# Rank products and exponential of the second expert part placed ahead of its first rows; eight places for scaled row pairs

### What does this kernel compute?

```python
x = x + 0.5 * _L0_ffn_ref(_layernorm(x), gate_w, w_gate, w_up, w_down)   # "f1"
x = x + _L0_attn_ref(_layernorm(x), Wq, Wkv_down, Wk_up, Wv_up, Wo)      # 8 heads of 64
x = x + 0.5 * _L0_ffn_ref(_layernorm(x), gate_w, w_gate, w_up, w_down)   # "f2"

def _L0_ffn_ref(x, gate_w, w_gate, w_up, w_down):
    logits = x @ gate_w.T                    # 8 experts
    sel = argmax(logits); rw = sigmoid(max(logits))
    for e in range(8):
        xs = x * (rw * (sel == e))[:, None]
        g, u = xs @ w_gate[e].T, xs @ w_up[e].T      # 128 inner features
        out = out + u * silu(g) @ w_down[e].T
```

### What does the change do?

In f2 the exponential moves ahead of the first three scaled rows on ScalarE, and the rank products ahead of the first two turns on PE. In f1 the eight scaled pairs of the first half get a place each: four in `rows_store`, two in `row_pairs`, and `latent_next` and `latent_now`; the waits for a place go, on ScalarE and on GpSimd. The third fold on PE waits only for the first fold's copies, the logits after it wait for the second's, and one pair of column copies on ScalarE goes ahead of two other steps. The variance of the late half in f2 is computed in six instructions in place of nine.

```diff
+        PLACES = [rows_store[:, k, :] for k in range(RING)] + [row_pairs[:, k, :] for k in range(2)] + \
+                 [latents[:, :, :].rearrange("p k n -> p (k n)") for latents in (latent_next, latent_now)]
+
+        def row_place(n):
+
+            return PLACES[n] if n < AHEAD_PAIRS else PLACES[n % RING]
...
             pe_fold(pe, 1)
             pe_fold(pe, 2)
+            pe.wait_ge(sem("fold_copied"), 4)
             logits_of(4)
...
+            columns(6)
             act_hot_id(act, 0)
             act_fold(act, 3)
-            columns(6)
             columns(7)
...
+            if g == "b":
+                nc.vector.tensor_tensor(total, half[:, :, 1], half[:, :, 4], ALU.add)
+                link(nc.vector.tensor_tensor(diff, half[:, :, 1], half[:, :, 4], ALU.subtract))
+                nc.vector.tensor_tensor(var, half[:, :, 2], half[:, :, 5], ALU.add)
+                link(nc.vector.tensor_tensor(diff, diff, diff, ALU.mult))
+                link(nc.vector.tensor_scalar(var, var, 1.0 / D, EPS, ALU.mult, ALU.add))
+                link(nc.vector.scalar_tensor_tensor(by_side, diff, 0.25, var, ALU.mult, ALU.add))
+                return
...
                 act.wait_ge(sem("scale_late"), 2 * (n // AHEAD_PAIRS) + 2)
-                if n >= RING:
+                if n >= AHEAD_PAIRS:
                     sent, count = rows_sent(n - RING)
                     act.wait_ge(sent, count)
-            nc.scalar.activation(rows_store[:, n % RING, j * D:(j + 1) * D], x_tile(t), ACT.Identity,
+            nc.scalar.activation(row_place(n)[:, j * D:(j + 1) * D], x_tile(t), ACT.Identity,
...
             for n in range(1, AHEAD_PAIRS, 2):
-                if n >= RING:
-                    sent, count = rows_sent(n - RING)
-                    pool.wait_ge(sent, count)
                 for j in range(2):
                     t = 2 * n + j
-                    nc.gpsimd.tensor_scalar(rows_store[:, n % RING, j * D:(j + 1) * D], x_tile(t),
+                    nc.gpsimd.tensor_scalar(row_place(n)[:, j * D:(j + 1) * D], x_tile(t),
...
             elif p >= 2:
-                pe.wait_ge(sem("fold_copied"), 2 * p)
+                pe.wait_ge(sem("fold_copied"), 2 if p == 2 else 2 * p)
...
+            if tag == "f2":
+                pe_ranks_late(pe, "b", NT - AHEAD)
             turn(0, 0)
             turn(1, 1)
-            if tag == "f2":
-                pe_ranks_late(pe, "b", NT - AHEAD)
             expert_tiles(pe, tag, tile)
...
             if tag == "f2":
+                act_exp_top_late(act, "b", AHEAD, NT)
                 for t in range(3):
                     scale_in(t, t)
-                act_exp_top_late(act, "b", AHEAD, NT)
                 copy_in(0, 0)
```

More of the change, by code:

```diff
@@ L762, in sp_scaled_rows @@
                 sp.dma_start(scaled_x[n // AHEAD_PAIRS][row:row + 2 * P, :].rearrange("(j p) d -> p j d", j=2),
-                             rows_store[:, n % RING, :].rearrange("p (j d) -> p j d", j=2)) \
+                             row_place(n).rearrange("p (j d) -> p j d", j=2)) \
                     .then_inc(rows_sent(n)[0], 16)
```

### What does the profiler show before the change?

The page is one execution under the profiler, slowest core; times in us unless marked ns, Lnnn a source line. Parts: engine busy times, 40 slices in busy tenths (PEclk is TensorE's granted clock), DMA queues, the critical chain, the costliest instruction groups (busy, mean ns, idle before and its releaser), DMA issues.

```text
span 1044.4 us, 14828 instructions
## 1 busy us (share of the span) xinstructions
PE 950.0 (91%) x5084; PEld 523.5 (50%) x5084; DVE 707.2 (68%) x1194; ACT 464.0 (44%) x767; POOL 701.3 (67%) x410
## 2 busy tenths in 40 slices
PE   5699875999899989999998999999999999996995
PEld 4488632444444554444446444444554444465884
DVE  5775687577778766677775477677665778666663
ACT  3484323544443344454442544444334444524662
POOL 1555620899889547767870777777547789984775
PEclk9899976999999999999999999999999999998998
DMA  9376620212212100000001000000100030016441
GB/s 332 127 210 169 171 91 17 67 41 53 67 16 77 71 1 1 1 1 1 1 1 71 1 1 1 1 1 1 71 1 1 2 122 1 1 47 180 142 141 54
DMA packets 41687, 61.52 MB, mean 59 GB/s; under 512 B 7114, under 2 KB 35278, under 8 KB 40592
## 3 DMA queue, kind: packets, MB, share of 16 engines
q1 hardware_dynamic: 23616, 31.26, 9.0%
q0 software_dynamic: 9024, 18.69, 7.0%
q10 hardware_dynamic: 8976, 10.63, 2.9%
HBM read 28.28 MB, written 26.64 MB: 53 GB/s over the span
## 4 chain that ended last, share of the span: by engine, by line
PE 66%; DVE 21%; POOL 5%; DMA 2%; issue 2%; ACT 2%; POOLq 0%; ACTq 0%; DVEq 0%; SPq 0%
PE ps_o L1385 15%; PE ps L1372 11%; DVE maxes L1185 10%; PE ps L1179 8%; PE ps L847 8%; DVE rows_store L1748 6%; PE ps_x L1159 5%; PE ps_o L865 3%; POOL arena_b L1852 3%; PE ps_x L1407 3%; PE ps L1536 2%; PE ps L831 2%; POOL sorted_x L1071 1%; PE ps_x L691 1%; PE ps_x L1251 1%
## 5 line engine op out<-in xcount | busy, mean ns | idle before, releaser
L1185 DVE TENSOR_REDUCE maxes<-ps 128x2 f32<-128x1024 f32 x256 | 310.6, 1217 | 188.3 <-PE ps L1179 187.7
L1852 POOL TENSOR_TENSOR arena_b<-arena_b 128x1024 f32<-128x1024 f32 x112 | 272.8, 2436 | 172.0 <-PE ps_o L1385 147.6
L1852 POOL TENSOR_TENSOR arena_b<-arena_b,hot_store 128x1024 f32<-128x1024 f32 x108 | 263.6, 2441 | 59.5 <-PE ps_o L1385 38.7
L1372 PE MATMUL ps<-q_split,keys_now 64*128 64x512 f32 x1536 | 206.0, 393 | 0.0
L1621 ACT ACTIVATE arena_b<-ps 128x1024 f32<-128x1024 f32 x144 | 143.2, 1023 | 100.5 <-PE ps L1372 100.5
L1372 PEld LDWEIGHTS ps<-q_split,keys_now 64*128 64x128 f32 x1536 | 145.9, 186 | 33.2 <-ACT arena_b L1621 1.6
L1385 PE MATMUL ps_o<-arena_b,latent_now 128*64 128x512 f32 x576 | 146.7, 606 | 0.4 <-ACT arena_b L1621 0.4
L1621 ACT ACTIVATE hot_store<-ps 128x1024 f32<-128x1024 f32 x112 | 111.9, 1022 | 57.9 <-PE ps L1372 57.9
L1748 DVE RECIPROCAL rows_store<-rows_store 128x256 f32<-128x256 f32 (+1 forms) x72 | 112.6, 1565 | 10.9 <-ACT rows_store L1632 10.9
L1385 PE MATMUL ps_o<-hot_store,latent_now 128*64 128x512 f32 x448 | 112.2, 603 | 0.0
L1179 PE MATMUL ps<-keys_max_now,q_split 64*128 64x512 f32 x384 | 94.0, 485 | 8.0 <-DVE maxes L1185 7.3
(11 more groups left out here) (286 smaller groups left out, 1136.7 us busy)
## 6 DMA issues: line engine op xcount, KB each, us to landing
sorted_y<-arena_b ACTq DMA_DIRECT2D x46, 128.0 KB, 2.3
x_res<-sorted_x SPq DMA_DIRECT2D x32, 130.0 KB, 2.6
x_res<-x_in SPq DMA_DIRECT2D x4, 1024.0 KB, 13.6
scaled_x<-rows_store SPq DMA_DIRECT2D x16, 256.0 KB, 2.9
keys_now<-keys_next SPq DMA_DIRECT2D x4, 1024.0 KB, 4.5
sorted_x<-blank SPq DMA_DIRECT2D x2, 1560.0 KB, 6.3
sorted_x<-blank SPq DMA_DIRECT2D x2, 1430.0 KB, 5.9
arena_a<-w_gu SPq DMA_DIRECT2D x1, 2048.0 KB, 15.5
```

Source lines behind the costliest of these rows:

```text
L1185: nc.vector.tensor_reduce(maxes[:, 2 * m:2 * m + 2], bank[:, :, :], AX_X, ALU.max) \
L1372: last = nc.tensor.matmul(ps_s[n % 2][:, a, :], keys_now[h, key, k], query[h, p, q], start=False, stop=(kt >= KT - STRIDE and query is q_h ...
L1852: nc.gpsimd.tensor_tensor(t, t, prob(k, kt).rearrange("p a n -> p (a n)"), ALU.add) \
```

### How fast was the old version?

| | us |
|---|---|
| median of 3 runs (lowest, highest) | 1046.69 (1045.47, 1046.92) |
| the profiled execution's own time | 1046.71 |
| its span in the trace | 1044.4 |
| PE busy | 950.0 (91%) |
| DVE (VectorE) busy | 707.2 (68%) |
| POOL (GpSimd) busy | 701.3 (67%) |
| ACT (ScalarE) busy | 464.0 (44%) |
| token list of the first half written (DVE, line 491) | ends at 35.09 |
| last product of the late logits (PE, line 2004) | ends at 944.37 |

### Did it help?

The edit hardly moved the run time (-0.37%).

The changed kernel takes 1042.19 us (median of 7 runs, 1041.8 to 1044.36) against 1046.04 us for the kernel before (median of 7 runs, 1044.68 to 1046.92): ratio 0.9963, 95% interval 0.9953 to 0.9973, which is 3.9 us less, with 2.8 to 4.9 us inside the interval. Its profiled execution has a span of 1039.9 us against 1044.4 us, 4.5 us less.

What follows compares the result with a forecast made beforehand. The prediction took the tensor engine (PE) to set the pace through both expert parts. It summed 1046.7 - 1.7 (first part) - 1.0 (second part) = 1044.0 us, range 1042.3 to 1046.2 us.

Steps and rivals of the forecast that it cites:

- PE sets the pace through both expert parts: Both expert parts: the tensor engine sets the pace, so the change can act only where each part fills.
- The slot steps end 3 us sooner: Second part: moving the exponential too ends them about 3 us sooner, no longer holding the first gated product, some 0.6 us late.
- 1.0 us on the whole second part: Second part: gain counted for the sooner first gate-up and gated products together, 1.0 us.
- Moved rank products free 0.7 to 1.0 us: Second part: 17 rank products moved into PE's 6.72 us of waiting cost nothing, freeing the first gate-up product by 0.7 to 1.0 us.
- First part, 1.7 us: First part: eight places end GpSimd's wait; at most 2.2 us won at the second copy, about 0.5 us taken back, 1.7 us kept.
- the 0.5 us subtracted: First part: earlier GpSimd work beside VectorE's small routing steps takes back about 0.5 us.
- The shorter variance gives nothing: Second part: the shorter variance is hidden behind the late logits and gains nothing.

Runs made afterwards that it cites:

- first part's edits alone: Kernel before with only the eight places, the fold wait and the order of column copies changed: 1044.46 us against 1046.4 us, ratio 0.9984.
- second part's edits alone: Kernel before with only the exponential and rank products moved ahead and the variance in six instructions: 1044.69 us against 1046.4 us, ratio 0.9983.

### Why was the prediction right and wrong?

The prediction was a faster kernel by 2.7 us, 1044.0 us, with a range down to 1042.3 us. It took 1042.19 us, 3.9 us less than before (2.8 to 4.9 us). The direction held; the size was too small, and the time lies just under the range. Of the 1.8 us between forecast and measurement 0.7 us is the starting value: the forecast counted from 1046.7 us, where seven runs of the kernel before gave 1046.04 us. The other 1.2 us is gain that was not foreseen.

**The main cause.** In the kernel before, GpSimd set the end. Its 16 late scatters and 46 row writes ran from 958.14 to 1036.71 us with never more than 0.3 us between them, while PE and VectorE had finished the last row by 1032.53. So the end followed the moment at which that queue is released, the late slots: time won on the way to it, in either part, moves the end until GpSimd catches up with PE. Both parts contribute, about equally as far as the intervals can tell: with the first part's edits alone the kernel took 1.7 us less (0.6 to 2.6), with the second part's alone 1.8 us less (0.8 to 2.8). Holding GpSimd alone, with additions of 5.5 us ahead of its row writes, made the kernel before 4.9 us slower, though VectorE's last row came no later.

**"PE sets the pace through both expert parts": failed for the second.** This is the step from which the rest follows. PE is 91% busy and GpSimd 67% over the span, and the chain of waits that the profile gives runs from PE's first turn at 952.21 us through PE up to VectorE's last row at 1032.53 and only then through GpSimd, so it shows nothing of writes that were back to back long before. Ahead of the first turn it runs through GpSimd too: 16 early scatters from 927.56 to 947.71 us, and then the load of the first rows, are what that turn waits for in the kernel before. The backlog was to be read from the end: four writes after VectorE's last row, spaced 1.29 us, with no gap above 0.3 us ahead of them. The Trainium skill, "Perfetto Trace Analysis", section Optimization Strategy, says that a kernel can have several regimes in which the most-contended engine changes; this case's traces agree, with 62 gapless calls at the end against a 67% share over the whole.

**"The slot steps end 3 us sooner": nearly right, and given the wrong value.** The forecast said that both moves bring the late slots 3 us forward. From the first early scatter to the first late one the traces show 30.58 us before and 28.17 us after, 2.41 us less, and 2.76 us less with the second part's edits alone. The prediction counted from it only that VectorE would no longer hold the first gated product, and put 1.0 us on the whole second part. What the slots were worth in the kernel before was that GpSimd's queue starts when they are there.

**"Moved rank products free 0.7 to 1.0 us": not what paid.** With the rank products alone ahead of the turns, the first gate-up product came 0.54 us sooner, the first late scatter 0.46 us sooner, and the kernel was not measurably faster (0.9998, 0.9989 to 1.0008). With the exponential alone it was 1.0005 (0.9996 to 1.0015). Either is worth little without the other, since the slots wait for both: with one move alone VectorE waited 3.04 us for the rank products, with the other alone 2.76 us for the exponential. The gain that was forecast for PE is there in two of the three traces that have all of the second part's edits: with the second part's edits alone VectorE's last row came 103.92 us after the first early scatter, and in the changed kernel with GpSimd held 104.04 us, against 104.97 us before. In the kernel before and in the one with the second part's edits alone GpSimd's writes end later than that, and hide it.

**Why not the full 2.8 us of the second part.** With its edits alone the stretch from the first early scatter to the last write was 2.8 us shorter (106.33 against 109.15 us). In the changed kernel GpSimd catches up with PE between 1019 and 1026 us, and the row writes then follow PE's tiles: 79.87 us from the first late scatter to the last write, where 78.5 us is gapless. So that trace's second part gains 1.1 us, near the 1.0 us that was forecast. That nearness is luck: VectorE's last row came 0.8 us later there than before (105.79 against 104.97 us, with PE longer at the lower clock), and the gain is GpSimd's sooner start. It, the first part's 2.07 us and 0.13 us before that make 3.3 of the 4.5 us by which the two spans differ. The other 1.2 us lies in the attention part, which no edit touches, where eight traces spread over 1.6 us; that it is chance is likely and not shown. That is a reason to read the gain from the timed runs and from the stretches, and not from two spans.

**"First part, 1.7 us": right in mechanism, slightly small.** GpSimd's wait of 2.56 us for a free place went, the gathers of sorted rows came 3.06 us sooner, and VectorE's statistics, which end at 41.4 us in either kernel, cut that down to a copy ending 2.38 us sooner. The traces give 2.0 us for the part. The error was the 0.5 us subtracted because GpSimd and VectorE would hinder each other. The 1.20 us a tile on which it rested is a mean of four that hides one: that tile took 2.94 us, over the whole of VectorE's two large comparisons, and the others 0.79, 0.55 and 0.55 us. Without the wait all four come ahead of the comparisons and take 2.35 us in place of 4.79, and VectorE's statistics began at 37.58 in place of 37.63 us.

**"The shorter variance gives nothing": consistent.** In the changed kernel it ended at 941.35 us and the copy behind it waited 1.10 us more for the late logits, so it was hidden. It was not timed by itself.

### What carries over to other kernels?

Where several engines run in step, compare the last item that each one handles: an engine that issues its last item some microseconds after its input was ready may have a backlog. Whether it has is told by its gaps: where none is longer than the usual 0.3 us, the kernel's end follows the moment at which that engine's run was released, whatever the busy shares say. The changed kernel's last write was also 2.25 us late, but behind gaps of 0.64 us. Look then for what releases it, and move all of its inputs together: here neither of two moves gave a gain that could be measured alone. Two traces can differ by a microsecond in a part that no edit touches, so take the stretches that the edit bounds and repeat them over several traces.

### What did the runs show of the hardware?

The time that PE spends at the lower of its two clocks, 1.2 GHz, after an idle stretch is not the same for the same work. After a wait of 4 us (3.95 and 4.04 us) with 17 rank products and two turns behind it, both traces below start the second part's gate-up products at that clock (2.07 us for four, against 1.03 us later); they differ in when it rises.

Timeline of PE with the second part's edits alone, 945 to 965 us:

```profile
952.32 2.07 PE L855 MATMUL ps<-arena_a,arena_b 128*128 x4 [0.33 <-ACT arena_b L980]
954.59 1.03 PE L855 MATMUL ps<-arena_a,arena_b 128*128 x4
955.79 1.03 PE L855 MATMUL ps<-arena_a,arena_b 128*128 x4
```

Windows of PE with the second part's edits alone, then in the kernel after (us, busy (count), granted clock as a share of 2.4 GHz, DMA share, GB/s):

```profile
948.00:952.00 4.00, 2.37 (x21) 0.50 0.69 188
952.00:956.00 4.00, 3.68 (x14) 0.68 0.77 189
956.00:960.00 4.00, 3.96 (x21) 1.00 0.95 279
...
948.00:952.00 4.00, 3.39 (x22) 0.50 0.92 257
952.00:956.00 4.00, 4.00 (x13) 0.50 0.83 241
956.00:960.00 4.00, 4.00 (x21) 0.91 0.96 276
```

With the second part's edits alone only the first tile's products were slow; in the kernel after the first three tiles' were (2.07, 1.92 and 1.80 us, shown above). From the first early scatter to VectorE's last row that made 103.9 us against 105.8 us. The kernel before needed 104.97 us with 2.06 and 1.49 us for its first two tiles. The changed kernel with GpSimd held, whose program is the same up to the hold, had 2.07, 1.32 and 1.03 us for its first three and needed 104.04 us. While GpSimd set the end this was hidden; it is most of the reason why the changed kernel, where PE is close behind, keeps less of its shorter way to the slots in this trace. The Trainium skill, "TensorE: Matmul & The Clock Gate", in Part 1 on the clock gate, calls the number of products at the lower clock variable from run to run; the traces agree, with 2.07, 1.92 and 1.80 us against 2.07, 1.32 and 1.03 us for the same program.

How much GpSimd and VectorE hinder each other depends on the operation. In the kernel before, three of GpSimd's second four scaled tiles took 0.79, 0.55 and 0.55 us, and the one beside VectorE's two comparisons of 128x1024 took 2.94 us. It covers them whole, and is longer than the other two by 2.39 us, about what the comparisons took.

Timelines of the kernel before, of GpSimd at 31.5 to 33.7 us and of all engines at 19 to 58 us:

```profile
31.05 2.94 POOL L751 TENSOR_SCALAR rows_store<-x_res 128x256 f32<-128x256 f32 x1
31.38 2.35 DVE L480 TENSOR_TENSOR hot_store<-st,count_p 128x1024 bf16<-128x1024 f32 x2
```

In the kernel after, the four tiles run ahead of the comparisons and take 2.35 us together in place of 4.79; the comparisons take 2.35 us in either. Beside VectorE's small steps a tile took 0.54 us, and it was VectorE's steps that grew: those on 128x8 numbers took 0.45 to 0.50 us beside GpSimd and 0.17 us elsewhere. The Trainium skill, "GPSIMD Engine Reference", section Specifications, names a shared interface to SBUF with contention for VectorE instructions that have two SBUF inputs or run in a two-port mode; the 2.94 us beside comparisons with two such inputs agree with it.
